# Mixing the first k input between the two halves' statistics of the next batch

### What is the reference?

```python
def ffn(x, W_r, W_k, W_v, mu_r, mu_k):            # per batch, x is 512 x 256
    x_prev = concatenate([zeros(1, C), x[:-1]])
    xr = mu_r * x + (1.0 - mu_r) * x_prev
    xk = mu_k * x + (1.0 - mu_k) * x_prev
    r = sigmoid(xr @ W_r)
    k_act = square(relu(xk @ W_k))
    return r * (k_act @ W_v)

x = x + 0.5 * ffn(layernorm(x), ...)
x = x + attention(layernorm(x), Wq, Wk, Wv, Wo, bo)
x = x + 0.5 * ffn(layernorm(x), ...)
```

### What does the change do?

VectorE's list has `stats("1", 1, 1)`, which waits for the load of the second half of batch 1, behind the two `mix_prev` of batch 0's k input and no longer in front of them. TensorE's list has ten blank products in front of the first k product where it had eight.

```diff
-            turn_f(0, 0); turn_f(0, 1); warm(8); k_high(0, 0); k_high(0, 1); k_low(0); turn_f(1, 0); turn_f(1, 1)
+            turn_f(0, 0); turn_f(0, 1); warm(10); k_high(0, 0); k_high(0, 1); k_low(0); turn_f(1, 0); turn_f(1, 1)
...
             first_stats(0); first_stats(1); first_stats(2); moments("1", 0); normalize_first(); one_less_mu()
-            stats("1", 1, 0); stats("1", 1, 1); mix_prev(0, "k", 0); mix_prev(0, "k", 1); moments("1", 1)
+            stats("1", 1, 0); mix_prev(0, "k", 0); mix_prev(0, "k", 1); stats("1", 1, 1); moments("1", 1)
             mix_low(dve, 0, "k"); mix_prev(0, "r", 0); mix_prev(0, "r", 1); normalize_f(1, 1); stats("1", 2, 0)
```

### Where does the old version spend its time?

How to read it: one execution, slowest core, us unless ns; L and a number is a source line. 1 busy time by engine, 2 the same in 40 slices (tenths; PEclk the granted TensorE clock), 3 DMA queues, 4 the chain that set the end, 5 groups by cost and what they waited for, 6 DMA issues and landing times.

```text
span 148.6 us, 3691 instructions; the slowest of 8 cores (145.5 to 148.6 us)
## 1 busy us (share of the span) xinstructions
PE 139.7 (94%) x1022; PEld 131.6 (89%) x1022; DVE 122.3 (82%) x288; ACT 97.0 (65%) x165; POOL 81.5 (55%) x89
## 2 busy tenths in 40 slices
PE   6954998999999999999999999999999999999991
PEld 6943898899989999998999998999999999889990
DVE  0556988989997999779998979599697999999943
ACT  2144989999778997108696356549860969589620
POOL 1051792639895420981319957550499379905293
PEclk9999599999999999999999999999999999999999
DMA  2699930000000000000000000000000000231025
GB/s 77 143 220 297 277 125 2 0 0 4 2 0 0 7 0 0 0 4 2 0 0 7 0 0 4 0 0 0 4 2 2 0 4 2 82 130 47 28 83 199
DMA packets 5986, 6.52 MB, mean 44 GB/s; under 512 B 592, under 2 KB 5072, under 8 KB 5968
## 3 DMA queue, kind: packets, MB, share of 16 engines
q1 hardware_dynamic: 5408, 5.97, 13.5%
q10 hardware_dynamic: 560, 0.33, 0.7%
HBM read 4.20 MB, written 2.10 MB: 42 GB/s over the span
## 4 chain that ended last, share of the span: by engine, by line
PE 84%; DMA 7%; ACT 3%; DVE 2%; issue 2%; SPq 1%; DVEq 0%; ACTq 0%
PE ps_a L351 12%; PE ps_d L365 10%; PE ps_c L351 9%; PE ps_c L359 8%; PE ps_d L435 7%; DMA res<-in_x 7%; PE ps_a L359 6%; PE ps_c L501 5%; PE ps_b L336 5%; PE ps_c L336 5%; PE ps_b L328 4%; PE ps_b L342 2%; PE ps_c L342 2%; PE ps_a L328 2%; PE ps_b L351 1%
## 5 line engine op out<-in xcount | busy, mean ns | idle before, releaser
L259 POOL TENSOR_TENSOR act_l<-act_k,act_h 128x512 fp32r<-128x512 f32 x8 | 10.2, 1297 | 15.4 <-ACT act_k L623 15.4
L293 POOL TENSOR_TENSOR res<-res,gate 128x512 f32<-128x512 f32 (+1 forms) x12 | 14.5, 1221 | 7.5 <-DVE gate L792 7.4
L567 ACT ACTIVATE z_f<-res,shift,rstd 128x256 f32<-128x256 f32 x21 | 11.2, 599 | 5.8 <-POOL shift L930 5.8
L721 DVE BATCH_NORM_STATS2 stats<-res 128x6 f32<-128x256 f32 x28 | 10.1, 413 | 2.3 <-DMA res<-in_x 1.8
L435 PE MATMUL ps_d<-z_a 128*128 128x256 f32 (+1 forms) x64 | 11.2, 328 | 0.0
L435 PEld LDWEIGHTS ps_d<-z_a 128*128 128x128 f32 x64 | 10.0, 191 | 1.0 <-issue 0.2
L250 POOL TENSOR_TENSOR mix1k_l<-mix1k,mix1k_h 128x512 fp32r<-128x512 f32 x4 | 5.5, 1378 | 8.1 <-ACT mix1k_h L605 8.1
L328 PE MATMUL ps_b<-constants,z_f 128*128 128x128 f32 x56 | 8.4, 278 | 1.5 <-DVE z_f L747 1.5
L524 PE MATMUL ps_d<-blank 128*128 128x128 f32 x58 | 8.4, 313 | 1.4 <-POOL blank L932 1.4
L524 PEld LDWEIGHTS ps_d<-blank 128*128 128x128 f32 x58 | 8.2, 228 | 1.4 <-issue 1.4
L926 POOL TENSOR_TENSOR rstd<-var,minus_half 128x4 f32<-128x4 f32 x8 | 9.2, 1144 | 0.2
(11 more groups left out here) (222 smaller groups left out, 519.1 us busy)
## 6 DMA issues: line engine op xcount, KB each, us to landing
res<-in_x SPq DMA_DIRECT2D x7, 256.0 KB, 7.5
out<-res SPq DMA_DIRECT2D x6, 256.0 KB, 2.2
out<-res SPq DMA_DIRECT2D x4, 128.0 KB, 1.7
res<-in_x ACTq DMA_DIRECT2D x1, 256.0 KB, 4.1
w_fk<-in_f_wk SPq DMA_DIRECT2D x1, 256.0 KB, 4.6
w_fr<-in_f_wr SPq DMA_DIRECT2D x1, 256.0 KB, 6.9
w_fv<-in_f_wv SPq DMA_DIRECT2D x1, 256.0 KB, 7.1
w_k<-in_wk SPq DMA_DIRECT2D x1, 256.0 KB, 7.2
```

Source lines behind the costliest of these rows:

```text
L259: done = eng.tensor_tensor(act_l[s][:, part, :], act_k[s][:, part, :], act_h[s][:, part, :].bitcast(F32), ALU.subtract)
L293: eng.tensor_tensor(stream, stream, gate[q % 2][:, part, :], ALU.add).then_inc(added[ADD_BY[2 * q + h]].sem, 1)
L567: act.activation(z[:, t, :], res[b][:, t, :], ACT.Identity, scale=rstd[n, b][:, t:t + 1], bias=shift[n, b][:, t:t + 1]).then_inc(made.sem, 1)
```

### What were the times without the change?

| what | value |
|---|---|
| median of 3 timed runs | 149.99 us (149.65 to 150.09) |
| the profiled execution's own time | 150.21 us |
| span of its slowest core, core 4 | 148.6 us |
| spans of the other cores | 145.5 to 146.9 us |
| core 4: the eight blanks in front of the first k product | 1.95 us, from 10.72 us |
| PE busy, share of the span | 139.7 us, 94% |
| DVE busy | 122.3 us, 82% |
| ACT busy | 97.0 us, 65% |
| POOL busy | 81.5 us, 55% |

### What happened to the run time?

Slower: a run takes 0.9% more time than it did.

The changed kernel takes 150.97 us (median of 17 runs, 149.91 to 152.15) where the kernel before, in 17 runs beside it, takes 149.65 us. The ratio is 1.009, 95% interval 1.006 to 1.012: slower by 0.9%. The profiled execution took 150.03 us, with a span of 148.4 us on its slowest core.

What follows compares the result with a forecast made beforehand. TensorE was taken to bound the kernel. The slowest span was to fall from 148.6 to 147.1 us or so; allowing for milder late cores, 1.0 us was taken, giving 149.0 us, range 148.2 to 149.9 us.

Steps and rivals of the forecast that it cites:

- TensorE sets the pace, and what the opening gains or loses reaches the end: Whole span: TensorE is busy for 94%, almost never idle from 30 us on, so opening gains or losses arrive undiminished.
- The k product follows the ten blanks without a gap, 1.7 us earlier on core 4: Core 4's opening: blanks end near 13.2 us, then the k product follows without gap or low clock, 1.7 us earlier.
- The moments come 1.2 us earlier on core 4, so the core ends near 147 us: Batch 1 on core 4: statistics end at 13.3, moments come 1.2 us earlier, and the core ends near 147 us.
- On a core with early input the moments come 0.1 to 0.3 us later: Core 3's opening: the mix waits for ScalarE until about 11.6 us; moments come at 13.75 us instead of 13.6.
- The slowest core gains: Slowest core's span: falls from 148.6 to 147.1 us or so, with core 3 replacing core 4 as the slowest.
- the later moments on cores with early input: If the slowest timed core has early input, only later moments remain: 150.2 us; chance of slower 0.11.

### Why was the prediction wrong?

It said 149.0 us, faster; measured were 150.97 us against 149.65, slower by 0.9%. The main cause is a collision of two engines that the new order creates. GpSimd's power step for batch 1 (`rstd`, 4 elements per partition) now starts 0.08 us behind VectorE's long subtraction of the first low half (`mix0k_l`, two operands in SBUF) and gets through only 0.89 us after that has ended: 2.04 or 2.05 us on all eight cores, against 1.04. The first product with W_r (the r product) waits behind it for the normalized tiles of batch 1. With VectorE held back 0.4 us so that the power step starts first, and the change otherwise complete, the ratio to the kernel before fell from 1.009 to 1.002 (0.998 to 1.006) and the fastest cores from 147.4 to 146.5 us. The hold itself, put into the kernel before, gave a ratio of 1.004 (1.000 to 1.008), so it explains none of that gain. The same collision in the kernel before, brought about by two small GpSimd operations ahead of the power step, gave 151.28 us, ratio 1.010 (1.003 to 1.018, four runs), with the fastest cores at 146.9 where they had 145.6. On such a core the collision alone thus costs 1.3 us, the later statistics alone 0.8 us (with VectorE held back before and after) and both together 1.8 us (147.4 us).

- **"TensorE sets the pace, and what the opening gains or loses reaches the end": right.** On an undisturbed core the r product came 1.4 us later and the core ended 1.8 us later; of the rest, 0.3 us is a wait of TensorE for the low half of the activation, which VectorE now makes later.
- **"The k product follows the ten blanks without a gap, 1.7 us earlier on core 4": right, 1.8 us (13.05 against 14.86).** But the step behind it is not bound by the k product. It is bound by the normalized tiles of batch 1, and these hang on the variance, the power step and the shift (minus the mean, times the result of the power step).
- **"The moments come 1.2 us earlier on core 4, so the core ends near 147 us": half right, and this is the step that failed.** They came 0.95 us earlier, the normalization by ScalarE 0.02 us later (16.84 against 16.82 us), as the power step took 1.00 us more. The forecast let the core's end follow the moments and had no term for a longer power step behind them; it did not ask what VectorE would be doing while GpSimd worked. Before, `mix0k_l` waited 0.26 us for ScalarE's rounding, and that wait gave GpSimd its head start of 0.11 us. The change made the rounding earlier and so removed the wait. Core 4 ended at 147.9 us. The kernel before already had a row of this kind: core 4's power step for batch 2 started 0.21 us behind another subtraction of two SBUF operands, took 1.38 us instead of 1.04, and ended 0.90 us after that subtraction.

```profile
21.29 0.69 DVE L275 TENSOR_TENSOR w_fv_l<-w_fv,w_fv_h 128x512 fp32r<-128x512 f32 x1
21.50 1.38 POOL L926 TENSOR_TENSOR rstd<-var,minus_half 128x4 f32<-128x4 f32 x1
```

- **A second collision followed from the first and was not foreseen either.** With the shift late, GpSimd starts its next long operation (`w_fr_l`) 0.02 us behind VectorE's normalization; that took 1.76 us for its two tiles, against 1.01 (and 0.73 with VectorE held back, where the two hardly overlap).
- **"On a core with early input the moments come 0.1 to 0.3 us later": mis-sized, 0.83 us** (variance at 3.46 us behind ScalarE's first scaling, against 2.63; 0.7 us on core 3). On such cores the mix already began as soon as ScalarE's first chunk was there, so moving it ahead started it only 0.04 us sooner (0.19 us on core 3). VectorE only idled 0.53 us where it had worked, and the two statistics (0.74 us) came on top. The forecast's sum had ScalarE's first chunk on core 3 at 11.6 us, by the 0.44 us by which VectorE's statistics began later than on core 4; ScalarE's own first scaling there began 0.62 us later (11.15 against 10.53 us). That is one part of the miss. With no collision left, the later statistics alone cost such a core about 0.8 us (146.5 against 145.7 us, both with VectorE held back).
- **"The slowest core gains": it gains less than the others lose.** In the profiled execution of the changed kernel all cores are alike up to the r product, counted from ScalarE's first scaling. The slowest core of a run stood 2.6 us above the fastest before (148.2 against 145.6, medians over the timed runs) and stands 2.0 us above it after (149.4 against 147.4). A late first load still makes a slow core: with three blanks added in TensorE's new gap, one whose first scaling started at 11.91 us, against 10.0, ended at 149.3 us at full clock. So 0.6 us was gained on spread and 1.8 us lost on all: 1.2 us net, the 0.8 to 0.9% measured. Without the collision an estimate is 0.9 us lost and 0.6 us gained; measured, the slowest core stood at 148.5 us against 148.2, and the ratio of 1.002 (0.998 to 1.006) can't be told from no change.
- **The clock and the blanks** are not the main cause. Behind the new idle time the granted clock fell towards the lower level (1.2 GHz) on four cores (core 1: 0.57 as the mean from 19 to 23 us), and these, with the r product at the same place as the others, ended 0.2 to 0.9 us later than a core at full clock. But with that gap filled by three blank products the time was 150.93 us (ratio 1.007, 1.004 to 1.010), and with eight blanks for ten in front of the first k product it was 150.94 us (ratio 1.008, 1.005 to 1.012).

The prediction named the later moments on cores with early input as the way to a slower kernel, and gave it 150.2 us and a chance of 0.11. The direction was that, the size was not: with the collision taken out the loss in the time fell from 0.9% to 0.2%, and on a core with early input from 1.8 to 0.9 us.

The Trainium skill, GPSIMD Engine Reference, section Specifications, says that GpSimd shares its SBUF interfaces with VectorE, with contention for VectorE instructions in a two-port mode or with two inputs in SBUF. The traces agree: `mix0k_l` has two inputs in SBUF and the power step was held behind it for 1.00 us, while `w_fr_l` kept its 1.29 us beside VectorE's mix of the r input (before, core 1), of which one input lies in PSUM.

### What carries over to other kernels?

When a change moves a long VectorE operation with two SBUF operands, look up which small GpSimd operations start just behind it, above all those on the chain to the next normalization: a duration read from the trace before holds only while the neighbours keep their order. A short wait that seems to cost nothing (here 0.26 us) may be what orders two engines; removing it needs a new reason for that order. And on several cores, price a reordering on the early ones too: it costs all of them, and pays only on the core that waited.

### What did the runs show of the hardware that was not expected?

- A GpSimd operation of 1.04 us starting 0.08 us behind a VectorE subtraction of 1.23 us took 2.04 us; starting 0.19 us behind, 1.97 us; at the same moment, 1.04 us, with VectorE's row at 1.27 us; 0.11 us ahead, 1.04 us, with VectorE's at 1.23 us. It is held to the end of the other, not slowed: both late ones end 0.89 to 0.90 us after it. So does the one in the kernel before that started 0.21 us behind a subtraction of 0.69 us (1.38 us, end 0.90 us after it).
- It goes the other way too: VectorE's `z_f` of 128x256 took 1.43 us for its first tile and 0.40 us for the second, while GpSimd's `w_fr_l` ran for 1.27 us (changed kernel, core 1). The GpSimd operation had started 0.02 us behind VectorE's, and still VectorE's was the one held.
- Timelines of different cores, laid on ScalarE's first scaling, agree to 0.06 us up to the r product in the changed kernel (it starts 9.08 or 9.09 us behind it on seven cores, 9.03 on the eighth). In the kernel before they spread from 7.70 to 9.52 us.
